# Other instruction orders for three engines of a gated-delta-rule and mixture-of-experts kernel

## The chip, the cores and the metric

One core of a Trainium2 chip. The time is the device time of one launch in microseconds (us); the kernel before takes 1129.57 us (median of 3 runs, 1129.15 to 1129.63).

## The reference

The input is x of 4 x 256 x 256 (batch, sequence, width). It is layer-normalised to xn, and the output is x plus two branches of xn:

```
mixed = silu(causal_conv4(xn @ w_qkv)); q, k (16 heads), v (32 heads), each of 128
q, k = l2norm(q), l2norm(k);  beta = sigmoid(xn @ w_b);  g = -exp(A_log) * softplus(xn @ w_a + dt_bias)
for t in 256 steps:  St *= exp(g_t);  St += k_t (v_t - k_t St) beta_t;  o_t = q_t St
branch 1 = (rmsnorm(o) * norm_weight * silu(xn @ w_z)) @ w_out
branch 2 = top-2 of 8 experts (silu(x w1g) * (x w1u)) @ w2, weighted, plus a shared expert of width 1024
```

## The kernel before, in words

A first block (to about 254 us of the profile) does the layer norm, the router, the shared expert and the routed experts. A second block does the attention branch, one group per key head: 16 groups, each with one key head, two value heads and four batches. The recurrence is done in matrix form: per group 16 triangular blocks of 128 x 128 are built, and inverted, in two stages: GpSimd inverts the 32 x 32 blocks on the diagonal by elimination, and TensorE joins these into larger inverses.

The second block is software-pipelined in iterations b = -2 to 16 (NG is 16). Iteration b does the back part of group b, the front part of group b+1, the first projections of group b+2, and the output projection of group b-1. What each engine does in an iteration, and in which order, is written out by hand as a list of items; an engine does its list strictly in order, and waits inside an item for semaphores of others. ORDER is the list of TensorE, ORDER_A that of ScalarE, ORDER_V that of VectorE (lines 738 to 743); OWN holds lists of their own for iterations -1, 0, 13, 14, 15 and 16. Iterations 1 to 12 use the three general lists. The items:

- P0 to P7: projection of one block of q, k or v (6 matmuls, L1267 to L1269); ScalarE makes the first convolution tap (L1023), VectorE the other three (L1134); S0 to S7 is the Silu behind it (L1031, L1034). P0 to P3 belong to group b+2, P4 to P7 to group b+1. Z0 to Z3: projection and Silu of the gate (L1041). W: ScalarE rounds the next weights (L1015), GpSimd makes their remainder (L962).
- D0 to D3: VectorE scans that make decays of one batch (two TENSOR_TENSOR_SCAN each, L1143, both inputs in SBUF); E0 to E3: ScalarE scales part of them (L1066). SQ: sums of squares of q and k; SK: their root on ScalarE (L1071).
- K0 to K3: TensorE makes the products of keys and queries of one batch (L1308, L1310), and VectorE turns them into rows of the tile nm (4 instructions, L1171). VectorE's K item waits for TensorE's K item and for ScalarE's E item of the same number.
- LA1, LA2, LB1, LB2: TensorE joins the inverted small blocks, ScalarE copies the results (LA1 is L1329 and L1331 on TensorE, L1075 on ScalarE). U1, N21, U2, O: the products with v and the outputs. VT: v transposed (ScalarE L1108).
- SO: sums of squares of the outputs, and their root on ScalarE (L1120). OUT0 to OUT7: the output projection of one tile of rows (L1407), added to the accumulator on VectorE.

Between K3 of iteration b and LA1 of iteration b+1 lies a path through other engines. SyncE's lines of one iteration are, in order: load_weights(b+2), blocks_back(b), blocks_out(b+1), load_decays(b+2), load_w_out(b).

- blocks_out: SyncE waits until VectorE has made all of nm (K3 is the last), writes the diagonal blocks to DRAM in four transfers (L887), waits for these, and reads them back with another layout in two (L892).
- eliminate: GpSimd makes 31 steps of two instructions (L982, L985) and a copy (L988).
- blocks_back: SyncE waits for GpSimd's last instruction, writes the result to DRAM in four transfers (L900, L903), and reads it back in seven (L909, L913); LA1 on TensorE waits for the first two of L909, `te.wait_ge(turned_in, 32 * b + 32)`.
- load_w_out waits until VectorE has done OUT7 (L879), and load_weights stands behind it in SyncE's queue.

TensorE's results go to two rings of PSUM banks: three (pj) for P and Z, five (rg) for all else, given out in the order of TensorE's list; an item waits until the one three (or five) users before it has been read.

Of the kernel before, what the change touches and what calls it, by code (L numbers as in the profile page):

```python
# [58 lines left out]
def build(nc, x, w_heads, w_out, w_b, w_a, dt_bias, A_log, norm_w, router_w, w_up, w_down, out):  # L59
# [6 lines left out]
    with ExitStack() as ctx:  # L66
# [587 lines left out]
        with ExitStack() as c3:  # L654
# [83 lines left out]
            ORDER_A = ("SQ SO P4 E0 Z0 E1 Z1 P5 E2 Z2 W SK S4 LA1 E3 P6 LA2 Z3 S5 LB1 P7 S6 LB2 U1_0 P0 U1_1 S7 P1 S0 P2 "  # L740
                       "U2_0 U2_1 S1 P3 O0 VT0 O1 VT1 S2 O2 O3 VT2 S3 VT3").split()
# [12 lines left out]
            OWN = {
                -1: (
                    ("P4 P5 SQ P6 K0 K1 K2 K3 P7 P0 P1 VT0 VT1 VT2 P2 P3 VT3").split(),
                    ("P4 W SQ E0 E1 SK P5 E2 E3 S4 P6 S5 P7 S6 P0 S7 P1 VT0 S0 P2 S1 VT1 P3 S2 VT2 VT3 S3").split(),
                    ("D0 D1 D2 P4 SQ D3 K0 K1 K2 K3 MIX P5 P6 P7 P0 P1 P2 P3").split(),
                ),
                0: (  # L760
                    ("Z0 Z1 P4 P5 SQ K0 Z2 Z3 P6 K1 K2 K3 LA1 P7 LA2 P0 LB1 P1 LB2 P2 U1_0 U1_1 N21_0 N21_1 U2_0 U2_1 "
                     "VT0 P3 VT1 O0 O1 O2 O3 VT2 VT3").split(),
                    ("SQ Z0 P4 Z1 E0 P5 S4 Z2 W P6 S5 E1 E2 E3 SK LA1 Z3 P7 LA2 LB1 S6 S7 LB2 P0 U1_0 U1_1 P1 S0 U2_0 P2 "
                     "U2_1 S1 P3 VT0 O0 S2 VT1 O1 O2 O3 VT2 S3 VT3").split(),
                    ("D0 D1 D2 P4 P5 SQ D3 K0 K1 K2 K3 P6 P7 P0 N21_0 N21_1 P1 P2 P3 O0 O1 O2 O3").split(),
                ),
                NG - 3: (
                    ("SO P4 Z0 SQ K0 K1 OUT0 Z1 Z2 Z3 OUT1 P5 OUT2 OUT3 LA1 P6 P7 K2 K3 LA2 OUT4 P0 LB1 OUT5 P1 LB2 P2 "
                     "U1_0 OUT6 U1_1 N21_0 N21_1 U2_0 U2_1 OUT7 VT0 P3 O0 O1 VT1 O2 VT2 O3 VT3").split(),
                    ("SQ P4 Z0 SO E0 E1 Z1 Z2 S4 W P5 Z3 S5 E2 P6 LA1 P7 E3 LA2 SK LB1 S6 P0 LB2 U1_0 S7 P1 U1_1 U2_0 S0 "  # L770
                     "P2 S1 U2_1 VT0 O0 P3 S2 VT1 O1 O2 VT2 O3 VT3 S3").split(),
                    ("SO D0 D1 SQ P4 K0 K1 D2 OUT0 P5 OUT1 OUT2 OUT3 D3 K2 K3 P6 P7 OUT4 OUT5 P0 OUT6 N21_0 N21_1 P1 P2 "
                     "OUT7 O0 P3 O1 O2 O3").split(),
                ),
                NG - 2: (
                    ("P4 Z0 SO SQ K0 K1 Z1 K2 OUT0 K3 P5 LA1 P6 OUT1 LA2 OUT2 OUT3 OUT4 LB1 OUT5 OUT6 LB2 P7 Z2 Z3 U1_0 "
                     "OUT7 U1_1 N21_0 N21_1 U2_0 U2_1 VT0 VT1 VT2 O0 O1 O2 O3 VT3").split(),
                    ("P4 E0 SQ SO E1 E2 S4 E3 P5 Z0 Z1 LA1 P6 S5 LA2 LB1 S6 LB2 P7 U1_0 S7 SK U1_1 U2_0 U2_1 Z2 O0 VT0 "
                     "VT1 O1 VT2 Z3 O2 O3 VT3").split(),
                    ("D0 P4 SO D1 SQ D2 K0 K1 D3 K2 K3 OUT0 P5 OUT1 OUT2 P6 OUT3 OUT4 P7 OUT5 OUT6 OUT7 N21_0 N21_1 O0 "  # L780
                     "O1 O2 O3").split(),
                ),
                NG - 1: (
                    ("Z0 Z1 Z2 SO OUT0 OUT1 OUT2 OUT3 LA1 OUT4 LA2 OUT5 LB1 OUT6 OUT7 LB2 Z3 U1_0 U1_1 N21_0 N21_1 U2_0 "
                     "U2_1 O0 O1 O2 O3").split(),
                    ("Z0 SO Z1 LA1 LA2 LB1 Z2 LB2 U1_0 U1_1 U2_0 U2_1 O0 Z3 O1 O2 O3").split(),
                    ("SO OUT0 OUT1 OUT2 OUT3 OUT4 OUT5 OUT6 OUT7 N21_0 N21_1 O0 O1 O2 O3").split(),
                ),
                NG: (
# [668 lines left out]
```

## Time and profile before

| | |
|---|---|
| median of 3 runs | 1129.57 us |
| profiled execution | 1138.18 us, span of its instructions 1136.3 us |
| busy share of the span | TensorE 91%, weight loads 70%, VectorE 71%, ScalarE 56%, GpSimd 46% |
| mean granted clock of TensorE | 0.969 of full |
| iterations 1 to 12 | 50 to 52 us each |

A row of the timeline has the start, the duration, the engine and the line, what is written and read, and in square brackets the idle time of the engine ahead of it and what ended it. Rows of SyncE (SPq) are issues of transfers; when a transfer lands stands in the view of its line.

### The profile page before, as it was taken

What the parts mean: (1) busy time and instruction counts of PE and PEld (TensorE: products, weight loads), DVE (VectorE), ACT (ScalarE), POOL (GpSimd) and SP (SyncE); (2) the same over time, 40 slices, a digit from 0 to 9 for tenths busy, and PEclk for the clock granted to TensorE, in tenths of its full rate; (3) what the DMA queues carried; (4) which work ended last, traced back from release to release, by engine and by line L of the source; (5) the groups of instructions that cost most, each with busy time, mean ns of one, the idle gap of its engine ahead of it and who ended that gap; (6) DMA issues with size and microseconds to landing.
All of it is one profiled execution on the core that took longest, in us unless ns stands there. A gap on an engine that the chain in (4) does not pass through costs nothing.

```text
span 1136.3 us, 22257 instructions
## 1 busy us (share of the span) xinstructions
PE 1037.4 (91%) x8190; PEld 793.7 (70%) x8190; DVE 810.4 (71%) x1469; ACT 635.2 (56%) x1176; POOL 524.6 (46%) x1140
## 2 busy tenths in 40 slices
PE   3979999987579999999999999999999999896987
PEld 3768666654447878786877778786877778684866
DVE  4542222218967988989898888889798888888444
ACT  2412122215548676767767676777766676664542
POOL 3331000007557374745648374755738374635620
PEclk9989999998789999999999999999999999998979
DMA  9930111014332514332342524332341524232121
GB/s 324 383 132 17 33 47 38 24 42 154 111 67 82 119 49 108 72 123 45 112 75 82 120 56 102 72 122 45 113 86 72 119 59 112 60 94 41 33 36 47
DMA packets 183513, 103.16 MB, mean 91 GB/s; under 512 B 155632, under 2 KB 169584, under 8 KB 180080
## 3 DMA queue, kind: packets, MB, share of 16 engines
q1 hardware_dynamic: 181872, 97.55, 31.2%
q0 software_dynamic: 1536, 4.20, 1.1%
q8 instruction: 67, 1.10, 0.4%
q14 instruction: 38, 0.31, 0.1%
HBM read 79.77 MB, written 21.95 MB: 90 GB/s over the span
## 4 chain that ended last, share of the span: by engine, by line
PE 48%; DVE 12%; ACT 6%; POOL 5%; issue 4%; DMA 2%; SPq 0%; DVEq 0%; ACTq 0%; POOLq 0%
PE rg L1407 8%; DVE nm L1171 5%; PE rg L1390 5%; PE rg L1374 5%; PE pj L1267 5%; PE pj L1269 4%; PE pj L1268 4%; DVE conv L1134 3%; PE rg L1382 3%; PE rg L1308 2%; ACT vn L1108 2%; ACT sqk L1060 2%; PE rg L1391 2%; POOL rows L985 2%; POOL rows L982 2%
## 5 line engine op out<-in xcount | busy, mean ns | idle before, releaser
L982 POOL TENSOR_TENSOR rows<-rows,halves 128x126 f32<-128x126 f32 (+22 forms) x496 | 189.3, 382 | 258.0 <-DMA halves<-n_scratch 220.4
L1134 DVE SCALAR_TENSOR_TENSOR conv<-pj,taps,conv 128x510 f32<-128x510 f32 (+2 forms) x384 | 283.6, 743 | 30.3 <-ACT conv L1023 21.1
L985 POOL TENSOR_TENSOR rows<-rows 128x126 f32<-128x126 f32 (+22 forms) x496 | 197.2, 398 | 38.9
L1267 PE MATMUL pj<-xhi,whi 128*128 128x512 f32 x384 | 169.7, 442 | 17.7 <-DVE conv L1134 12.6
L1268 PE MATMUL pj<-xlo,whi 128*128 128x512 f32 x384 | 155.2, 404 | 0.0
L1269 PE MATMUL pj<-xhi,wlo 128*128 128x512 f32 x384 | 155.2, 404 | 0.0
L1171 DVE SCALAR_TENSOR_TENSOR nm<-rg,wneg,eg 128x512 f32<-128x512 f32 (+1 forms) x256 | 139.0, 608 | 14.5 <-PE rg L1310 12.7
L1023 ACT ACTIVATE conv<-pj,taps 128x512 f32<-128x512 f32 x128 | 87.8, 686 | 103.7 <-PE pj L1269 101.4
L1407 PE MATMUL rg<-wo,gated 128*128 128x256 f32 x512 | 132.5, 395 | 0.2 <-DVE nm L1171 0.2
L1267 PEld LDWEIGHTS pj<-xhi,whi 128*128 128x128 f32 x384 | 74.3, 193 | 58.2 <-issue 37.2
L1407 PEld LDWEIGHTS rg<-wo,gated 128*128 128x128 f32 x512 | 95.6, 195 | 16.0 <-issue 2.2
L1143 DVE TENSOR_TENSOR_SCAN eg<-eg,start 128x256 f32<-128x256 f32 x128 | 89.0, 745 | 0.0
L1269 PEld LDWEIGHTS pj<-xhi,wlo 128*128 128x128 f32 x384 | 74.2, 193 | 18.0
L1268 PEld LDWEIGHTS pj<-xlo,whi 128*128 128x128 f32 x384 | 74.7, 195 | 13.7
L1237 DVE SCALAR_TENSOR_TENSOR acc<-rg,fr,acc 128x256 f32<-128x256 f32 x128 | 60.9, 476 | 28.0 <-PE rg L1407 27.5
L1390 PE MATMUL rg<-nm,zz 128*128 128x256 f32 x256 | 77.5, 384 | 1.9 <-ACT zz L1100 0.7
L1108 ACT ACTIVATE vn<-rg,ssk 128x128 f32<-128x128 f32 x256 | 73.1, 385 | 0.1
L990 POOL MEMSET rf<- 128x2048 f32 x1 | 1.8, 1809 | 148.9 <-POOLq L200 148.9
L1215 DVE SCALAR_TENSOR_TENSOR gated<-rg,nwneg,zs 128x512 f32<-128x512 f32 x64 | 46.3, 746 | 31.8 <-ACT sq L1116 16.9
L1100 ACT COPY zz<-rg 128x512 f32<-128x512 f32 x64 | 37.3, 583 | 55.0 <-PE rg L1374 55.0
L1308 PE MATMUL rg<-kq 128*128 128x512 f32 x128 | 67.1, 606 | 0.2 <-DVE nm L1171 0.2
L1374 PEld LDWEIGHTS rg<-vn,rf 128*128 128x128 f32 x512 | 64.0, 191 | 3.8 <-ACT rf L1094 0.4
(197 smaller groups left out, 1999.9 us busy)
## 6 DMA issues: line engine op xcount, KB each, us to landing
eg<-eg_scratch SPq DMA_DIRECT2D x16, 1536.0 KB
...
```

Of the source, the lines that this page charges most:

```text
L982: gp.tensor_tensor(tmp, rb[:, 0:r, t:t + 1].to_broadcast([P, r, w]), nb[:, t:t + 1, t + 1:].to_broadcast([P, r, w]), ALU.mult).then_inc(el ...
L985: gp.tensor_tensor(rb[:, 0:r, t + 1:], rb[:, 0:r, t + 1:], tmp, ALU.add).then_inc(elim, 1)
L1108: ins = a.activation(vn[:, c * BH + 2 * i + r, :], it.bank[item][:, (2 * r + c) * P:(2 * r + c + 1) * P], ACT.Copy, scale=ssk[:, 2 * i + c ...
L1134: v.scalar_tensor_tensor(out=y, in0=it.pbank[item][:, :, 0:S - s], scalar=taps[par][:, piece(j)[0], KS - 1 - s:KS - s], in1=y, op0=ALU.mul ...
L1171: v.scalar_tensor_tensor(out=nm[par][:, bh, lo:lo + 2 * w].rearrange("p (w s) -> p w s", w=2), in0=bank, scalar=wneg[:, 2 * b_ + c, r:r + ...
L1267: te.matmul(bank, whi[par][w], xhi[:, k, cols], start=(k == 0), stop=False)
L1268: te.matmul(bank, whi[par][w], xlo[:, k, cols], start=False, stop=False)
L1269: ins = te.matmul(bank, wlo[par][w], xhi[:, k, cols], start=False, stop=(k == KD - 1))
L1308: te.matmul(bank[:], kq[:, i, 1, 0:P], kq[:, i, :, :].rearrange("p w s -> p (w s)"), start=True, stop=True)
L1374: ins = te.matmul(bank[:, q * P:(q + 1) * P], rf[:, 2 * m + c, :], vn[:, c * BH + m, :], start=True, stop=True)
L1390: te.matmul(bank[:, r * S:(r + 1) * S], zz[:, s, :], nm[odd][:, s, 0:S], start=True, stop=False)
L1407: ins = te.matmul(bank[:, r * D:(r + 1) * D], gated[:, r, t * P:(t + 1) * P], wo[:, r, :], start=True, stop=True)
```

## The change

The three general lists and the lists of iterations -1, 0, 13, 14 and 15 are replaced; the items themselves, the set of items in each list, SyncE's and GpSimd's program and every transfer stay as they are: no line of SyncE is in the diff, and SyncE issues the same transfers before and after (GpSimd issues 32 indirect ones, before and after). Iterations 0 and 14 have K3 ahead of LA1 in TensorE's list before and after, and iteration 15 has no K item; their lists are left out below.

```diff
-            ORDER = ("SO P4 Z0 SQ Z1 K0 K1 OUT0 Z2 P5 Z3 K2 OUT1 OUT2 P6 P7 LA1 K3 LA2 OUT3 OUT4 LB1 OUT5 LB2 P0 OUT6 "
-                     "U1_0 U1_1 N21_0 N21_1 P1 U2_0 P2 P3 U2_1 VT0 OUT7 O0 VT1 O1 O2 O3 VT2 VT3").split()
-            ORDER_A = ("SQ SO P4 E0 Z0 E1 Z1 P5 E2 Z2 W SK S4 LA1 E3 P6 LA2 Z3 S5 LB1 P7 S6 LB2 U1_0 P0 U1_1 S7 P1 S0 P2 "
-                       "U2_0 U2_1 S1 P3 O0 VT0 O1 VT1 S2 O2 O3 VT2 S3 VT3").split()
-            ORDER_V = ("SO D0 D1 SQ P4 K0 D2 OUT0 K1 P5 OUT1 K2 D3 OUT2 K3 P6 OUT3 OUT4 OUT5 P7 OUT6 N21_0 P0 N21_1 P1 "
-                       "P2 OUT7 P3 O0 O1 O2 O3").split()
+            ORDER = ("Z0 SO P4 Z1 SQ K0 OUT0 Z2 K1 P5 Z3 P6 OUT1 OUT2 LA1 K2 K3 P7 LA2 OUT3 OUT4 LB1 P0 LB2 OUT5 OUT6 "
+                     "U1_0 U1_1 N21_0 N21_1 OUT7 U2_0 P1 U2_1 P2 VT0 VT1 O0 O1 P3 O2 VT2 O3 VT3").split()
+            ORDER_A = ("SQ Z0 P4 Z1 E0 E1 SO P5 SK Z2 W LA1 S4 E2 E3 P6 LA2 Z3 S5 LB1 LB2 S6 P7 U1_0 U1_1 P0 S7 U2_0 P1 "
+                       "U2_1 S0 P2 VT0 VT1 O0 O1 S1 P3 O2 VT2 S2 O3 S3 VT3").split()
+            ORDER_V = ("D0 SO D1 P4 SQ OUT0 K0 K1 D2 P5 OUT1 OUT2 D3 K2 K3 P6 OUT3 OUT4 OUT5 OUT6 P7 N21_0 N21_1 OUT7 P0 "
+                       "P1 P2 O0 O1 P3 O2 O3").split()
...
                 -1: (
-                    ("P4 P5 SQ P6 K0 K1 K2 K3 P7 P0 P1 VT0 VT1 VT2 P2 P3 VT3").split(),
-                    ("P4 W SQ E0 E1 SK P5 E2 E3 S4 P6 S5 P7 S6 P0 S7 P1 VT0 S0 P2 S1 VT1 P3 S2 VT2 VT3 S3").split(),
-                    ("D0 D1 D2 P4 SQ D3 K0 K1 K2 K3 MIX P5 P6 P7 P0 P1 P2 P3").split(),
+                    ("P4 P5 SQ K0 K1 P6 K2 P7 K3 P0 P1 P2 VT0 VT1 VT2 P3 VT3").split(),
+                    ("P4 SQ W E0 E1 SK P5 S4 E2 E3 P6 S5 P7 S6 P0 S7 P1 VT0 S0 P2 VT1 S1 P3 VT2 S2 S3 VT3").split(),
+                    ("D0 D1 D2 D3 SQ P4 K0 K1 K2 K3 MIX P5 P6 P7 P0 P1 P2 P3").split(),
...
                 NG - 3: (
-                    ("SO P4 Z0 SQ K0 K1 OUT0 Z1 Z2 Z3 OUT1 P5 OUT2 OUT3 LA1 P6 P7 K2 K3 LA2 OUT4 P0 LB1 OUT5 P1 LB2 P2 "
...
-                    ("SQ P4 Z0 SO E0 E1 Z1 Z2 S4 W P5 Z3 S5 E2 P6 LA1 P7 E3 LA2 SK LB1 S6 P0 LB2 U1_0 S7 P1 U1_1 U2_0 S0 "
...
-                    ("SO D0 D1 SQ P4 K0 K1 D2 OUT0 P5 OUT1 OUT2 OUT3 D3 K2 K3 P6 P7 OUT4 OUT5 P0 OUT6 N21_0 N21_1 P1 P2 "
...
+                    ("P4 P5 SO SQ Z0 Z1 K0 K1 OUT0 Z2 Z3 P6 OUT1 OUT2 P7 LA1 K2 K3 LA2 P0 OUT3 LB1 OUT4 OUT5 LB2 P1 U1_0 "
...
+                    ("P4 SQ E0 P5 Z0 Z1 SO E1 S4 S5 Z2 W E2 Z3 LA1 P6 E3 LA2 LB1 S6 P7 P0 LB2 SK U1_0 U1_1 S7 S0 P1 U2_0 "
...
+                    ("D0 P4 P5 SO SQ D1 D2 K0 D3 K1 OUT0 OUT1 OUT2 K2 K3 P6 OUT3 OUT4 P7 OUT5 P0 N21_0 N21_1 P1 P2 OUT6 "
```

## Rows read from the trace of the kernel before

**Rows 1.** Page, part 1: TensorE's busy time, share of the span, instructions.
```profile
PE 1037.4 (91%) x8190; PEld 793.7 (70%) x8190; DVE 810.4 (71%) x1469; ACT 635.2 (56%) x1176; POOL 524.6 (46%) x1140
```

**Rows 2.** Stretch, length, busy time of each engine, granted clock, DMA share, GB/s.
```profile
379.30:990.10 610.80, 591.85 (x5461) 466.84 (x5460) 538.41 (x949) 429.85 (x815) 358.34 (x819) 1.00 0.35 88
```

**Rows 3.** Timeline, TensorE: first matmul of LA1, iterations 1, 6, 7, 13.
```profile
379.34 0.21 PE L1329 MATMUL rg<-halves,nm 32*32 32x32 f32 x1
...
633.07 0.21 PE L1329 MATMUL rg<-halves,nm 32*32 32x32 f32 x1
...
683.96 0.21 PE L1329 MATMUL rg<-halves,nm 32*32 32x32 f32 x1
...
990.15 0.18 PE L1329 MATMUL rg<-halves,nm 32*32 32x32 f32 x1 [3.65 <-issue]
```

**Rows 4.** Timeline, VectorE: K3 of iteration 6.
```profile
635.79 2.19 DVE L1171 SCALAR_TENSOR_TENSOR nm<-rg,wneg,eg 128x512 f32<-128x512 f32 x4 [0.18 <-PE rg L1310]
```

**Rows 5.** Timeline, SyncE's issues: blocks_out of iteration 6, blocks_back of iteration 7.
```profile
638.01 2.54 SPq L887 DMA_DIRECT2D n_scratch<-nm  x4
642.16 1.13 SPq L892 DMA_DIRECT2D halves<-n_scratch  x2
...
677.43 1.20 SPq L900 DMA_DIRECT2D rt_scratch<-halves  x2
...
680.88 0.77 SPq L909 DMA_DIRECT2D p<-rt_scratch  x1
```

**Rows 6.** Line L909: its transfers, from issue to landing.
```profile
DMA to landing us min/median/max: 2.5/2.9/4.3
```

**Rows 7.** Timeline, GpSimd: first and last of eliminations ahead of iterations 7 and 13.
```profile
647.07 0.24 POOL L982 TENSOR_TENSOR rows<-rows,halves 128x31 f32<-128x31 f32 x1 [13.49 <-DMA halves<-n_scratch]
...
676.27 1.14 POOL L988 COPY halves<-rows 128x512 f32<-128x512 f32 x1
...
953.89 0.24 POOL L982 TENSOR_TENSOR rows<-rows,halves 128x31 f32<-128x31 f32 x1 [13.96 <-DMA halves<-n_scratch]
...
982.32 1.11 POOL L988 COPY halves<-rows 128x512 f32<-128x512 f32 x1
```

**Rows 8.** Timeline, ScalarE in iteration 6: S4, then LA1 and E3.
```profile
631.91 0.64 ACT L1034 ACTIVATE vT<-conv 128x512 f32<-128x512 f32 x1
...
634.32 0.62 ACT L1075 COPY p<-rg 128x512 f32<-128x512 f32 x1 [1.77 <-PE rg L1331]
634.82 0.69 ACT L1066 ACTIVATE eg<-eg 128x128 f32<-128x128 f32 x2
```

**Rows 9.** Timeline: D2 of iteration 7 on VectorE, GpSimd beside it and undisturbed.
```profile
674.92 1.26 DVE L1143 TENSOR_TENSOR_SCAN eg<-eg,start 128x256 f32<-128x256 f32 x2
...
674.91 0.71 POOL L982 TENSOR_TENSOR rows<-rows,halves 128x16 f32<-128x16 f32 x1
...
1085.24 0.22 POOL L982 TENSOR_TENSOR rows<-rows,halves 128x16 f32<-128x16 f32 x1
```

**Rows 10.** ScalarE's table loads ahead of SK, by form.
```profile
L1071 ACT ACT_TABLE_LOAD x16 | 20.5, 1283 | 0.3
```

**Rows 11.** Timeline, VectorE: K0, then K1 to K3 of iteration -1.
```profile
276.60 2.19 DVE L1171 SCALAR_TENSOR_TENSOR nm<-rg,wneg,eg 128x512 f32<-128x512 f32 x4 [1.79 <-issue]
279.37 6.39 DVE L1171 SCALAR_TENSOR_TENSOR nm<-rg,wneg,eg 128x512 f32<-128x512 f32 x12 [0.58 <-PE rg L1310]
```

**Rows 12.** Timeline, VectorE: K2 and K3 of iteration 13.
```profile
997.21 4.29 DVE L1171 SCALAR_TENSOR_TENSOR nm<-rg,wneg,eg 128x512 f32<-128x512 f32 x8 [5.34 <-PE rg L1310]
```

**Rows 13.** Busy time by stretch (columns as in Rows 2): around LA1, iterations 5, 13.
```profile
581.00:583.00 2.00, 0.79 (x9) 0.33 (x9) 2.00 (x5) 0.21 (x1) 1.10 (x4) 1.00 0.82 88
583.00:586.00 3.00, 3.00 (x110) 2.15 (x113) 1.55 (x4) 1.77 (x4) 0.00 (x0) 1.00 0.69 96
...
987.00:991.00 4.00, 0.85 (x54) 0.88 (x55) 3.86 (x9) 1.22 (x3) 1.57 (x4) 1.00 0.86 106
991.00:994.00 3.00, 3.00 (x30) 2.42 (x24) 0.88 (x2) 0.22 (x1) 0.00 (x0) 0.64 0.43 62
```

More of the change, by code:

```diff
@@ L755, in build @@
                 -1: (
-                    ("P4 P5 SQ P6 K0 K1 K2 K3 P7 P0 P1 VT0 VT1 VT2 P2 P3 VT3").split(),
-                    ("P4 W SQ E0 E1 SK P5 E2 E3 S4 P6 S5 P7 S6 P0 S7 P1 VT0 S0 P2 S1 VT1 P3 S2 VT2 VT3 S3").split(),
-                    ("D0 D1 D2 P4 SQ D3 K0 K1 K2 K3 MIX P5 P6 P7 P0 P1 P2 P3").split(),
-                ),
-                0: (
[L761 to L765, printed above, removed]
+                    ("P4 P5 SQ K0 K1 P6 K2 P7 K3 P0 P1 P2 VT0 VT1 VT2 P3 VT3").split(),
@@ new lines, in build @@
+                    ("P4 SQ W E0 E1 SK P5 S4 E2 E3 P6 S5 P7 S6 P0 S7 P1 VT0 S0 P2 VT1 S1 P3 VT2 S2 S3 VT3").split(),
+                    ("D0 D1 D2 D3 SQ P4 K0 K1 K2 K3 MIX P5 P6 P7 P0 P1 P2 P3").split(),
+                ),
+                0: (
+                    ("Z0 Z1 P4 P5 SQ K0 Z2 K1 Z3 K2 P6 P7 K3 LA1 LA2 P0 LB1 P1 LB2 P2 U1_0 U1_1 N21_0 N21_1 U2_0 U2_1 P3 "
+                     "O0 VT0 O1 VT1 O2 O3 VT2 VT3").split(),
+                    ("Z0 P4 E0 SQ P5 S4 E1 Z1 SK E2 Z2 E3 W P6 LA1 Z3 LA2 S5 P7 LB1 S6 P0 LB2 S7 P1 U1_0 U1_1 S0 P2 U2_0 "
+                     "U2_1 S1 P3 O0 VT0 O1 S2 O2 VT1 O3 VT2 S3 VT3").split(),
+                    ("D0 D1 P4 D2 P5 SQ K0 D3 K1 K2 K3 P6 P7 P0 N21_0 N21_1 P1 P2 O0 P3 O1 O2 O3").split(),
@@ L766, in build @@
                 ),
                 NG - 3: (
-                    ("SO P4 Z0 SQ K0 K1 OUT0 Z1 Z2 Z3 OUT1 P5 OUT2 OUT3 LA1 P6 P7 K2 K3 LA2 OUT4 P0 LB1 OUT5 P1 LB2 P2 "
-                     "U1_0 OUT6 U1_1 N21_0 N21_1 U2_0 U2_1 OUT7 VT0 P3 O0 O1 VT1 O2 VT2 O3 VT3").split(),
-                    ("SQ P4 Z0 SO E0 E1 Z1 Z2 S4 W P5 Z3 S5 E2 P6 LA1 P7 E3 LA2 SK LB1 S6 P0 LB2 U1_0 S7 P1 U1_1 U2_0 S0 "
-                     "P2 S1 U2_1 VT0 O0 P3 S2 VT1 O1 O2 VT2 O3 VT3 S3").split(),
-                    ("SO D0 D1 SQ P4 K0 K1 D2 OUT0 P5 OUT1 OUT2 OUT3 D3 K2 K3 P6 P7 OUT4 OUT5 P0 OUT6 N21_0 N21_1 P1 P2 "
-                     "OUT7 O0 P3 O1 O2 O3").split(),
+                    ("P4 P5 SO SQ Z0 Z1 K0 K1 OUT0 Z2 Z3 P6 OUT1 OUT2 P7 LA1 K2 K3 LA2 P0 OUT3 LB1 OUT4 OUT5 LB2 P1 U1_0 "
+                     "U1_1 N21_0 P2 N21_1 U2_0 P3 U2_1 VT0 OUT6 VT1 O0 O1 OUT7 O2 VT2 O3 VT3").split(),
@@ L774, in build @@
+                    ("P4 SQ E0 P5 Z0 Z1 SO E1 S4 S5 Z2 W E2 Z3 LA1 P6 E3 LA2 LB1 S6 P7 P0 LB2 SK U1_0 U1_1 S7 S0 P1 U2_0 "
+                     "P2 U2_1 VT0 S1 P3 O0 VT1 O1 O2 VT2 O3 S2 VT3 S3").split(),
+                    ("D0 P4 P5 SO SQ D1 D2 K0 D3 K1 OUT0 OUT1 OUT2 K2 K3 P6 OUT3 OUT4 P7 OUT5 P0 N21_0 N21_1 P1 P2 OUT6 "
+                     "P3 O0 O1 OUT7 O2 O3").split(),
                 ),
                 NG - 2: (
-                    ("P4 Z0 SO SQ K0 K1 Z1 K2 OUT0 K3 P5 LA1 P6 OUT1 LA2 OUT2 OUT3 OUT4 LB1 OUT5 OUT6 LB2 P7 Z2 Z3 U1_0 "
-                     "OUT7 U1_1 N21_0 N21_1 U2_0 U2_1 VT0 VT1 VT2 O0 O1 O2 O3 VT3").split(),
@@ L778, in build @@
-                    ("P4 E0 SQ SO E1 E2 S4 E3 P5 Z0 Z1 LA1 P6 S5 LA2 LB1 S6 LB2 P7 U1_0 S7 SK U1_1 U2_0 U2_1 Z2 O0 VT0 "
-                     "VT1 O1 VT2 Z3 O2 O3 VT3").split(),
-                    ("D0 P4 SO D1 SQ D2 K0 K1 D3 K2 K3 OUT0 P5 OUT1 OUT2 P6 OUT3 OUT4 P7 OUT5 OUT6 OUT7 N21_0 N21_1 O0 "
+                    ("P4 SO SQ Z0 Z1 K0 P5 K1 Z2 K2 K3 P6 LA1 LA2 OUT0 OUT1 OUT2 OUT3 OUT4 LB1 P7 LB2 U1_0 OUT5 OUT6 "
+                     "U1_1 N21_0 N21_1 OUT7 Z3 U2_0 U2_1 O0 VT0 VT1 O1 VT2 O2 VT3 O3").split(),
@@ L781, in build @@
+                    ("P4 SQ E0 Z0 Z1 P5 E1 SO E2 S4 E3 LA1 LA2 P6 Z2 S5 LB1 P7 LB2 S6 U1_0 U1_1 U2_0 S7 U2_1 Z3 O0 SK "
+                     "VT0 VT1 O1 VT2 O2 O3 VT3").split(),
+                    ("D0 P4 D1 SO SQ D2 K0 D3 K1 K2 K3 P5 OUT0 OUT1 OUT2 OUT3 P6 OUT4 OUT5 OUT6 P7 N21_0 N21_1 OUT7 O0 "
                      "O1 O2 O3").split(),
@@ L783, in build @@
                 NG - 1: (
-                    ("Z0 Z1 Z2 SO OUT0 OUT1 OUT2 OUT3 LA1 OUT4 LA2 OUT5 LB1 OUT6 OUT7 LB2 Z3 U1_0 U1_1 N21_0 N21_1 U2_0 "
+                    ("Z0 SO OUT0 OUT1 OUT2 OUT3 OUT4 OUT5 Z1 OUT6 LA1 OUT7 LA2 Z2 LB1 Z3 LB2 U1_0 U1_1 N21_0 N21_1 U2_0 "
                      "U2_1 O0 O1 O2 O3").split(),
-                    ("Z0 SO Z1 LA1 LA2 LB1 Z2 LB2 U1_0 U1_1 U2_0 U2_1 O0 Z3 O1 O2 O3").split(),
+                    ("SO Z0 Z1 LA1 LA2 LB1 LB2 U1_0 Z2 U1_1 Z3 U2_0 U2_1 O0 O1 O2 O3").split(),
                     ("SO OUT0 OUT1 OUT2 OUT3 OUT4 OUT5 OUT6 OUT7 N21_0 N21_1 O0 O1 O2 O3").split(),
```

## The prediction

> **What bounds the kernel now.** The page's busy shares come first [rows 1]: TensorE at 91%, nothing else over 71%, so TensorE looks like the bound. The stretch of the twelve regular periods (LA1 of iteration 1 to LA1 of iteration 13) shows that it is nearly, and not quite, so [rows 2]: 610.80 / 12 = 50.90 us a period, of which TensorE works 591.85 / 12 = 49.32, at full clock; 1.58 us a period are idle. What else has a period of 50.9? I followed, in the timeline, the one path that leads from an iteration into the next through other engines:
>
> - LA1 of iteration 6 starts at 633.07 [rows 3], and VectorE ends K3 of the same iteration at 635.79 + 2.19 = 637.98 [rows 4]: **4.91 us after LA1**. K3 stands behind LA1 in TensorE's list, and the reader is to see that it waited for TensorE (the bracket).
> - SyncE writes the blocks from 638.01 and reads them back from 642.16 [rows 5]; GpSimd begins at 647.07, after a wait for that transfer, and ends at 676.27 + 1.14 = 677.41, 30.34 us [rows 7].
> - SyncE issues the way back from 677.43, the last transfer that LA1 needs at 680.88 [rows 5]; with the median landing of 2.9 us [rows 6] it is there at 683.8. LA1 of iteration 7 starts at 683.96 [rows 3].
>
> So 633.07 to 683.96 is a closed loop of 50.89 us without slack: 4.91 from LA1 to K3, and 45.98 from K3 to the next LA1. TensorE's 49.3 us of work fit in beneath it. The number to find is what the new lists make of this loop.
>
> **The change part by part.** No instruction is added or removed but ScalarE's table loads, and no transfer changes its issuer. The profiled execution is taken as the base (1138.18 us, span 1136.3, so 1.9 around it); the median of the runs, 1129.57, is 8.6 us below it. If all of that lay in the twelve loops it would be 0.72 us each, and a loop of 50.2 would still be above TensorE's 49.3, so I add differences to the median unchanged.
>
> *From LA1 to K3, iterations 1 to 12.* Before, K2 and E2 stood ahead of LA1; only K3 and E3 were behind it. Now TensorE has LA1, K2, K3 and ScalarE has LA1, S4, E2, E3: whoever waits for the landing now holds back two batches of nm, not one, and with them S4. ScalarE's copy starts 634.32 - 633.07 = 1.25 after LA1, the next item 0.50 later, S4 takes 0.64 and E2 0.69 [rows 8]: 1.25 + 0.50 + 0.64 + 0.69 = 3.1 us. TensorE's K2 is ready sooner: in iteration 6 its K3, directly behind LA1, was ready at 635.79 - 0.07, 2.7 after LA1, so E2 decides. Two batches on VectorE at 2.15 each (8 instructions in 4.29 [rows 12]) end 3.1 + 4.3 = 7.4 us after LA1, in place of 4.91: **+2.5 us a loop, 12 x 2.5 = +30**. Bounds: 2.7 + 4.3 = 7.0 (+2.1) if TensorE decides, 8.0 (+3.1) if E2 and E3 come half a microsecond later; the nearest row is ScalarE's, hence 7.4. VectorE is free in time: what stands ahead of K2 in its list (D0 to D3, SO, SQ, P4, P5, OUT0 to OUT2, K0, K1) is the work that stood ahead of K3 before, less K2.
>
> *Elimination beside the scans.* GpSimd slows while VectorE scans: beside D2 a step on 16 elements took 0.71 us, undisturbed 0.22 [rows 9]. In the new list D2 comes behind OUT0, K0 and K1, by my estimate 2 us after GpSimd's last step (behind the items ahead of it in the list); D0 and D1 stay beside it. The elimination ahead of iteration 13, whose D2 also came too late to touch it, took 982.32 + 1.11 - 953.89 = 29.54 against 30.34 [rows 7]; over all twelve I take 0.7: **12 x -0.7 = -8.4**. Bounds: 0 if D2 still meets it, 12 x -0.8 = -9.6.
>
> By the Trainium skill (SBUF — State Buffer, section Who interferes with whom) a VectorE instruction with two SBUF inputs contends with a GpSimd instruction that reads SBUF, and "the other fully blocks". Were GpSimd stopped for all of D2, 1.26 us [rows 9], 12 x -1.26 = -15.1 would stand in place of -8.4; the elimination's two lengths show about half, and I go by these.
>
> *Start.* In iteration -1 VectorE idled 1.79 us ahead of K0 and 0.58 ahead of K1 [rows 11]. There ScalarE now squares ahead of W, TensorE makes K0 ahead of P6, and D3 goes ahead of SQ, so the nm of group 0 is done earlier, and with it the loop of group 0: **-2.0** (0 to -2.4).
>
> *Iteration 13.* Before, P6 and P7 stood between LA1 and K2, at a lowered clock: K3 ended at 997.21 + 4.29 = 1001.50, 11.35 us after LA1 at 990.15 [rows 3, 12]. Now K2 is directly behind, E2 ahead: 2.7 + 4.3 = 7.0, so **-4.4** (0 to -5).
>
> *Iterations 0 and 14* have K3 ahead of LA1 before and after, and 15 has none: 0, with +-2 for their other moves.
>
> *At no cost.* OUT7 goes ahead of P0, P1 and P2 on VectorE, so SyncE's load of w_out and, behind it, of the next weights go out earlier; both fall in GpSimd's 30 us, in which SyncE has nothing else of the loop. W and GpSimd's remainder move by an estimated 1 us (the table load), inside GpSimd's idle 13.49 us [rows 7]. SO and SK now share one table load of 1.28 us [rows 10], and the load back to Silu falls ahead of Z2. The gate projection Z2 is thereby read late, and P6, which takes its bank, waits an estimated 1.4 us; behind it on TensorE stand OUT1, OUT2 and LA1. 49.3 + 1.4 = 50.7 is under the new loop of 50.9 + 2.5 - 0.7 = 52.7, so the loop hides it with 2 us to spare. Without that cover all above 2 us would be added to each period.
>
> Sum: 30 - 8.4 - 2.0 - 4.4 = **+15.2 us**; 1129.6 + 15.2 = 1144.8, forecast 1145.
>
> **Rivals.**
>
> *TensorE sets the period, and the landing only coincides.* For it: 91% busy [rows 1], and in iterations 6 and 7 LA1 starts without an idle bracket [rows 3]. Against it: twelve periods with 1.58 us idle in each. If the way from K3 to LA1 could shrink by the 1.8 us that the new lists add to it, the period would be TensorE's 49.3 to 50.7, that is -1.6 to -0.2 over twelve, -19 to -2; with -2.0 and -4.4, 1104 to 1121, faster. It decides if LA1 to K3 plus the way back closes under 50.4.
>
> *The clock falls.* TensorE now stands before LA1, by 52.7 - 49.3 = 3.4 us a period, divided between P6 and LA1. Ahead of LA1 in iteration 13 it idled 3.65 us, and the clock after it was 0.64 of full, between the levels of 2.4 and 1.2 GHz; in iteration 5, idle 1.2 us ahead of LA1, it stayed at 1.00 [rows 3, 13]. At the lower level K2 and K3 would take twice their 1.4 us on TensorE (2.7 less LA1's 1.25), so that K3's products, not E2, decide: some +1.5 a loop, 12 x 1.5 = +18, 1163. The idle time is in two parts, with OUT1 and OUT2 between: against it. The Trainium skill (TensorE: Matmul & The Clock Gate, section HAM oscillation — how this bites in real kernels) describes just such kernels that wait in each pass and begin each burst slowly.
>
> *GpSimd is stopped for the whole of a scan.* D2 would then cost it 1.26 us [rows 9], and its leaving brings 12 x -1.26; against it stand the two lengths in rows 7. 30 - 15.1 - 2.0 - 4.4 = +8.5, 1138.
>
> *The gains eat the loss*: K2 ready at 7.0, -9.6, -2.4, -5 and -2 of the outer iterations: 12 x 2.1 = 25.2 - 19 = +6, 1136; to reach no change the way back would have to be 0.5 us shorter in each loop as well. That the change does nothing can't be: the path from LA1 to K3 is rewritten in its order.
>
> **How the numbers follow.** Forecast 1145 (1139 to 1152): 0.63. TensorE bound: 0.09. Clock: 0.10. Whole scans: 0.08. Gains eat the loss: 0.10, half of it within 0.2% of 1129.6 (2.3 us, about what a measurement of this kernel can tell from no change). Faster 0.09; same 0.05; slower 0.86. The range leaves out the TensorE case, the clock case and little more: 1133 to 1157, which also takes in the bounds of the loop's term (25 to 37) and of the scans.
>
> **What would show it.** The period from LA1 to LA1 at 52.7 with about 3 us of TensorE idle, most of it ahead of LA1 and P6; K3 ending 7.4 after LA1, VectorE's K2 waiting for ScalarE's E2; the elimination at 29.5; from K3 to LA1 45.3. Iteration 13 with K3 7.0 after LA1. The forecast is wrong if LA1 starts well after its landing, if K2 ends before LA1, if the elimination keeps 30.3 us (then 1153), or if the granted clock falls beneath 1.00 between LA1 and P7.

## The result, and the profile after

| | median | runs | ratio to the kernel before (95%) |
|---|---|---|---|
| before, same chip | 1129.36 us | 1128.35 to 1129.63 (4) | 1 |
| after | 1146.12 us | 1142.53 to 1156.25 (4) | 1.0166 (1.0130 to 1.0201) |
| forecast | 1145 us | range 1133 to 1157 | |

The change costs 16.8 us. Where they lie is read from the starts of LA1 in three profiled executions: the one shown ahead, a second one of the kernel before (the last of the runs below), and the one of after. The last two columns are after less each of them.

| stretch | before | before, second | after | forecast | after - before | after - second |
|---|---|---|---|---|---|---|
| start to first issue of the second block | 253.5 | 242.2 | 242.4 | 0 | -11.1 | +0.2 |
| to LA1 of iteration 0 | 78.3 | 76.7 | 75.7 | -2.0 | -2.6 | -1.0 |
| LA1 of 0 to LA1 of 1 | 47.5 | 47.8 | 45.8 | 0 | -1.8 | -2.1 |
| LA1 of 1 to LA1 of 13 | 610.8 | 612.8 | 638.8 | +21.6 | +28.0 | +25.9 |
| LA1 of 13 to LA1 of 14 | 58.1 | 59.6 | 54.0 | -4.4 | -4.1 | -5.6 |
| LA1 of 14 to LA1 of 15 | 45.5 | 43.7 | 46.0 | 0 | +0.5 | +2.3 |
| LA1 of 15 to the end | 42.6 | 41.2 | 38.0 | 0 | -4.6 | -3.2 |

The first line is the first block, which the change does not touch: 11 us of the profile shown of before belong to that one execution. Without this line the sums are +15.4 and +16.4.

The page's first part after (compare [rows 1]): ScalarE is busy 33 us less, by 26 table loads of 1.28 us that went, and the time is longer all the same.

```profile
PE 1034.5 (91%) x8190; PEld 787.2 (69%) x8190; DVE 808.1 (71%) x1469; ACT 602.3 (53%) x1150; POOL 521.0 (46%) x1140
```

The table loads ahead of SK, from the view of line L1071 (compare [rows 10]): 4 in place of 16.

```profile
L1071 ACT ACT_TABLE_LOAD  x4: 1283/1283/1283, 260.3 to 1085.7; - x4
```

The twelve regular periods (columns of [rows 2]): 638.70 / 12 = 53.2 us a period, TensorE busy 603.22 / 12 = 50.3 of it, so idle for 3.0, and the clock at 0.98 where it was 1.00.

```profile
363.90:1002.60 638.70, 603.22 (x5478) 470.31 (x5479) 543.83 (x952) 403.86 (x796) 356.59 (x818) 0.98 0.33 84
```

TensorE's timeline: the stall at P6 in iteration 5 (it is 1.4 us in each of iterations 1 to 12), and the first matmul of LA1 in iterations 5 and 6 (compare [rows 3]; 575.34 to 627.76 is a period of 52.4).

```profile
570.29 0.50 PE L1267 MATMUL pj<-xhi,whi 128*128 128x512 f32 x1 [1.39 <-ACT zs L1041]
...
575.34 0.18 PE L1329 MATMUL rg<-halves,nm 32*32 32x32 f32 x1 [1.66 <-issue]
...
627.76 0.18 PE L1329 MATMUL rg<-halves,nm 32*32 32x32 f32 x1 [1.81 <-issue]
```

What LA1 of iteration 6 waited for stands in SyncE's timeline, with the times to landing of the two transfers of L909 that are issued there (compare [rows 5] and [rows 6]). The later one, issued at 624.47, lands 3.2 us on, at 627.67, and LA1 starts 0.09 us behind it. So it does in all of iterations 1 to 12: the loop sets when LA1 starts.

```profile
624.47 0.78 SPq L909 DMA_DIRECT2D p<-rt_scratch  x1
...
DMA to landing us min/median/max: 2.9/3.0/3.2
```

VectorE's timeline: K2 and K3 (8 instructions of nm) of iterations 5, 6 and 13 (compare [rows 4] and [rows 12]).

```profile
578.40 4.29 DVE L1171 SCALAR_TENSOR_TENSOR nm<-rg,wneg,eg 128x512 f32<-128x512 f32 x8 [2.15 <-ACT eg L1066]
...
631.87 4.29 DVE L1171 SCALAR_TENSOR_TENSOR nm<-rg,wneg,eg 128x512 f32<-128x512 f32 x8 [3.35 <-PE rg L1310]
...
1006.22 4.30 DVE L1171 SCALAR_TENSOR_TENSOR nm<-rg,wneg,eg 128x512 f32<-128x512 f32 x8 [3.27 <-PE rg L1310]
```

In iteration 5 K3 ends at 578.40 + 4.29 = 582.69, 7.35 after LA1, and the bracket says that K2 waited for ScalarE's E2. In iteration 6 it ends 8.4 after LA1, and the bracket names TensorE. ScalarE in iteration 5 (compare [rows 8]): copy, S4, then E2 and E3 in one row.

```profile
576.58 0.62 ACT L1075 COPY p<-rg 128x512 f32<-128x512 f32 x1 [4.97 <-PE rg L1331]
577.09 0.63 ACT L1034 ACTIVATE vT<-conv 128x512 f32<-128x512 f32 x1
577.61 1.27 ACT L1066 ACTIVATE eg<-eg 128x128 f32<-128x128 f32 x4
```

The way back, GpSimd's first and last instruction ahead of iteration 6 (compare [rows 7]): 619.89 + 1.14 - 591.38 = 29.65 us. D2 on VectorE comes just behind it (compare [rows 9]). From K3 to LA1 it is 627.76 - 582.69 = 45.07.

```profile
591.38 0.24 POOL L982 TENSOR_TENSOR rows<-rows,halves 128x31 f32<-128x31 f32 x1 [15.31 <-DMA halves<-n_scratch]
...
619.89 1.14 POOL L988 COPY halves<-rows 128x512 f32<-128x512 f32 x1
```

```profile
621.18 1.26 DVE L1143 TENSOR_TENSOR_SCAN eg<-eg,start 128x256 f32<-128x256 f32 x2
```

The clock: the stretches ahead of LA1 and behind it in iterations 6 and 8 (columns of [rows 13]; the clock is the third number from the end; 1.00 is 2.4 GHz and 0.50 is 1.2).

```profile
622.00:627.50 5.50, 3.39 (x14) 2.56 (x14) 4.87 (x9) 1.87 (x2) 3.49 (x2) 1.00 0.80 132
627.50:632.00 4.50, 4.24 (x69) 2.97 (x70) 1.15 (x3) 2.86 (x7) 0.72 (x3) 0.65 0.45 62
730.00:735.50 5.50, 3.39 (x14) 2.56 (x14) 4.87 (x10) 2.18 (x3) 3.40 (x2) 1.00 0.80 132
735.50:740.00 4.50, 4.31 (x75) 3.14 (x76) 2.59 (x4) 2.87 (x7) 0.99 (x4) 1.00 0.44 61
```

Ahead of LA1 the two are nearly alike (1.81 and 1.42 us idle); behind it the clock was 0.65 in iteration 6 and 1.00 in iteration 8. In the 4.5 us behind LA1 the clock was below 1.00 in six of the twelve (2, 6, 7, 9, 11, 12: 0.54 to 0.68); there the bracket of VectorE's K2 names TensorE, and K3 ends 7.9 to 9.4 after LA1. In the other six it stays at 1.00, the bracket names E2, and K3 ends 7.35 after LA1. The mean of twelve is 7.90.

VectorE in iteration -1 (compare [rows 11]): K0 to K3 are one row of 16 instructions without a bracket, so no idle time is left ahead of K0 and K1.

```profile
263.53 8.53 DVE L1171 SCALAR_TENSOR_TENSOR nm<-rg,wneg,eg 128x512 f32<-128x512 f32 x16
```

The end, from LA1 of iteration 15, before:

```profile
1093.70:1136.30 42.60, 35.52 (x366) 29.18 (x366) 16.57 (x34) 12.03 (x20) 0.00 (x0) 0.83 0.14 38
```

and after, with a higher clock and 6.9 us less busy time for about as many matmuls:

```profile
1102.50:1140.50 38.00, 28.61 (x360) 23.91 (x360) 13.67 (x28) 11.87 (x20) 0.00 (x0) 0.96 0.16 43
```

### The profile page after: what moved, and what is told of

Same layout as the page of the kernel before. It is cut to its first block, busy times and chain, and to the rows that moved or that the text cites. A ratio compares the mean times of both kernels' runs of the same rounds, so it can differ in the third digit from the quotient of the medians.

```text
span 1140.5 us, 22231 instructions
## 1 busy us (share of the span) xinstructions
PE 1034.5 (91%) x8190; PEld 787.2 (69%) x8190; DVE 808.1 (71%) x1469; ACT 602.3 (53%) x1150; POOL 521.0 (46%) x1140
## 4 chain that ended last, share of the span: by engine, by line
PE 63%; issue 5%; ACT 4%; DVE 3%; POOL 2%; DMA 1%; SPq 0%; ACTq 0%; DVEq 0%; POOLq 0%
PE rg L1407 10%; PE pj L1267 7%; PE pj L1268 6%; PE pj L1269 6%; PE rg L1308 5%; PE rg L1374 5%; PE rg L1390 5%; PE rg L1382 3%; PE rg L1391 2%; PE rg L1310 2%; PE rg L1318 2%; PE rg L1353 2%; PE rg L1329 1%; PE rg L1362 1%; DVE nm L1171 1%
## 5 line engine op out<-in xcount | busy, mean ns | idle before, releaser
L982 POOL TENSOR_TENSOR rows<-rows,halves 128x126 f32<-128x126 f32 (+22 forms) x496 | 186.4, 376 | 275.2 <-DMA halves<-n_scratch 237.6
L985 POOL TENSOR_TENSOR rows<-rows 128x126 f32<-128x126 f32 (+22 forms) x496 | 194.2, 392 | 38.9
L1267 PE MATMUL pj<-xhi,whi 128*128 128x512 f32 x384 | 173.1, 451 | 33.4 <-ACT zs L1041 17.1
L1407 PE MATMUL rg<-wo,gated 128*128 128x256 f32 x512 | 127.7, 390 | 0.0
L1407 PEld LDWEIGHTS rg<-wo,gated 128*128 128x128 f32 x512 | 95.2, 193 | 15.2 <-issue 1.7
L1237 DVE SCALAR_TENSOR_TENSOR acc<-rg,fr,acc 128x256 f32<-128x256 f32 x128 | 61.3, 479 | 48.8 <-PE rg L1407 48.0
L1143 DVE TENSOR_TENSOR_SCAN eg<-eg,start 128x256 f32<-128x256 f32 x128 | 91.9, 761 | 0.5
L1308 PE MATMUL rg<-kq 128*128 128x512 f32 x128 | 79.2, 704 | 0.0
L1390 PE MATMUL rg<-nm,zz 128*128 128x256 f32 x256 | 76.7, 381 | 1.7 <-ACT zz L1100 1.5
L1374 PE MATMUL rg<-vn,rf 128*128 128x128 f32 x512 | 65.0, 276 | 2.5 <-ACT rf L1094 2.5
L1240 DVE SCALAR_TENSOR_TENSOR acc<-rg,fr,acc 128x256 f32<-128x256 f32 x128 | 61.9, 484 | 4.5
```

What stands on the lines that cost most here:

```text
L982: gp.tensor_tensor(tmp, rb[:, 0:r, t:t + 1].to_broadcast([P, r, w]), nb[:, t:t + 1, t + 1:].to_broadcast([P, r, w]), ALU.mult).then_inc(el ...
L985: gp.tensor_tensor(rb[:, 0:r, t + 1:], rb[:, 0:r, t + 1:], tmp, ALU.add).then_inc(elim, 1)
L1143: v.tensor_tensor_scan(decay, decay, start[:, 0:S], 0.0, ALU.mult, ALU.add).then_inc(decay_made, 1)
L1267: te.matmul(bank, whi[par][w], xhi[:, k, cols], start=(k == 0), stop=False)
L1308: te.matmul(bank[:], kq[:, i, 1, 0:P], kq[:, i, :, :].rearrange("p w s -> p (w s)"), start=True, stop=True)
L1374: ins = te.matmul(bank[:, q * P:(q + 1) * P], rf[:, 2 * m + c, :], vn[:, c * BH + m, :], start=True, stop=True)
```

## The experiments

"Period" is the twelve periods from LA1 of 1 to LA1 of 13, divided by 12, in the run's profile. "TensorE" is its busy time in one period. The last column is the time from the start of LA1 to the end of K3, as the mean of iterations 1 to 12. Each ratio is to runs of the kernel before on the same chip as the run. "From P4 to P4" below is from the start of that item on TensorE in one iteration to its start in the next. The diffs show the parts of the lists that differ, not whole lines.

| kernel | ratio to before (95%) | period | TensorE | K3 after LA1, mean |
|---|---|---|---|---|
| before | 1 | 50.9 | 49.3 | 4.9 |
| after | 1.0166 (1.0130 to 1.0201) | 53.2 | 50.3 | 7.9 |
| 1: after, K2 ahead on two engines | 1.0066 (1.0029 to 1.0102) | 52.4 | 49.6 | 6.3 |
| 2: before, K2 behind LA1 | 1.0268 (1.0203 to 1.0334) | 53.8 | 50.8 | 7.9 |
| 3: only the other iterations' lists | 0.9932 (0.9905 to 0.9959) | 51.2 | 49.6 | 5.0 |
| 4: only the general lists | 1.0272 (1.0213 to 1.0332) | 53.9 | 50.3 | 8.0 |
| 5: after, P7 ahead of LA1 | 1.0203 (1.0164 to 1.0241) | 53.4 | 50.1 | 8.0 |
| 6: after, Z2 early | 1.0274 (1.0223 to 1.0324) | 54.2 | 51.0 | 8.5 |
| 7: after, 28 elimination steps | 0.9888 (0.9845 to 0.9931) | 51.1 | 49.4 | 7.4 |
| 8: before, 28 elimination steps | 0.9861 (0.9824 to 0.9898) | 50.1 | 49.3 | 5.1 |
| 9: 1, and K2 ahead on VectorE | 1.0047 (1.0025 to 1.0070) | 51.9 | 49.4 | 5.6 |
| 10: 9, and Z2 early | 0.9921 (0.9893 to 0.9949) | 51.0 | 49.2 | 5.6 |
| 11: 3, and D2 behind K1 | 0.9908 (0.9875 to 0.9942) | 50.9 | 49.7 | 5.4 |

**1. K2 back ahead of LA1, in the kernel after.**

```diff
 ORDER
-  OUT1 OUT2 LA1 K2 K3 P7
+  OUT1 K2 OUT2 LA1 K3 P7
 ORDER_A
-  W LA1 S4 E2 E3
+  W E2 LA1 S4 E3
```

> The kernel after, with K2 put back ahead of LA1 in iterations 1 to 12: TensorE's general list has K2 between OUT1 and OUT2, ScalarE's has E2 ahead of LA1; VectorE's list is untouched. Loop theory: only K3 and E3 are then behind the landing, K3 ends about 5.5 us after LA1 in place of 7.3, the loop is 5.5 + 45.2 = 50.7, TensorE's own 49.3 + 1.4 is as long, so the period falls from 53.2 to about 50.8 and the time by some 12 x 2.4 = 29 us, to 1114 to 1122. If TensorE's order as a whole, the wait of P6 or the outer iterations made the kernel slower: no change, 1140 to 1148.

It gained 1%, some 11 us of the 29 that were expected. The loop was relieved (K3 5.7 to 6.7 after LA1), but from P4 to P4 the iterations take 52.2 us in ten of eleven cases, and in five of the twelve LA1 starts 0.6 to 3.7 us after its landing: something else has become the bound. TensorE's timeline of K3 in iteration 8 shows part of it, a wait for a bank that VectorE's K2 has still to read:

```profile
738.13 1.12 PE L1308 MATMUL rg<-kq 128*128 128x512 f32 x2
...
740.04 0.70 PE L1310 MATMUL rg<-kq 128*128 128x256 f32 x2 [0.79 <-DVE nm L1171]
```

**2. K2 behind LA1, in the kernel before** (all three engines, nothing else changed).

```diff
 ORDER
-  Z3 K2 OUT1 OUT2 P6 P7 LA1 K3
+  Z3 OUT1 OUT2 P6 P7 LA1 K2 K3
 ORDER_A
-  P5 E2 Z2 W SK S4 LA1 E3
+  P5 Z2 W SK S4 LA1 E2 E3
 ORDER_V
-  OUT1 K2 D3 OUT2 K3
+  OUT1 D3 OUT2 K2 K3
```

> The kernel before, with K2 moved behind LA1 in iterations 1 to 12 on all three engines (K2 and E2 directly behind LA1, VectorE's K2 directly ahead of K3), all else as before. Loop theory: K3 ends 7.0 us after LA1 (LA1, copy, E2, two batches of nm) in place of 4.9, the way back stays at 46.0 since D2 still meets the elimination, period 53.0: 12 x 2.1 = +25, 1150 to 1160 with the clock falling in some periods. If it is not the loop: within 5 us of 1129.

As expected, but for the size: the period grew by 2.9 us and not by 2.1. This one move costs as much as all the general lists (run 4). Here too the clock fell behind LA1 in six of twelve iterations; in the other six K3 ends 7.0 after LA1, as worked out.

**3 and 4. The two halves of the change**: the kernel before with only the new lists of the other iterations, and with only the new general lists.

> General lists of before, with the lists of iterations -1, 0, 13, 14 and 15 of after. Theory: the outer iterations alone give -2.6 (start), -4.1 (LA1 of 13 to LA1 of 14) and -4.6 (end), as the two traces have them: -9 to -12 us, 1117 to 1121. If the gains at the ends depend on the general lists: nearer 1129.

> General lists of after, with the lists of iterations -1, 0, 13, 14 and 15 of before. Theory: the loops alone cost 12 x 2.3 = +28, 1153 to 1163; this run and the one with the outer lists alone add up to the whole change (+17). If the parts are not independent, the sum misses by over 5 us.

The general lists cost 2.7%, as expected; the others gain 0.7%, 8 us, just less than the expected 9 to 12. The sum, +2.0%, is above the whole change's +1.7%, within the intervals.

**5. P7 ahead of LA1.**

```diff
 ORDER
-  OUT1 OUT2 LA1 K2 K3 P7 LA2
+  OUT1 OUT2 P7 LA1 K2 K3 LA2
```

> The changed kernel with one edit: in the general iteration's TensorE list P7 (1.6 us of matmuls) stands ahead of LA1 instead of behind K3, so that TensorE has work while the loop's landing is awaited; the scalar and vector lists stay, and nothing is taken from the way from LA1 to K3. Theory (the loop's way LA1 to K3 carries the whole cost of 7.4 us; what lies above it in single loops is the granted clock that falls after TensorE's idle time of some 3.3 us): the idle time ahead of LA1 shrinks from 1.4 to 1.9 us to about 0.2, the granted clock stays up in the windows in which it fell, LA1 to K3 is 7.3 to 7.5 in all 12 loops, the period 52.3 to 52.7, the time 1134 to 1140 and the runs lie closer together than the changed kernel's 1142 to 1156. Rival (the fall of the clock does not come from this idle time): LA1 to K3 stays at 7.4 to 9.3 from loop to loop, and the time at 1142 to 1150.

The rival's figures came (K3 7.35 to 9.4 after LA1, 1148.7 us), but they do not speak for it: the idle time ahead of LA1, which was to go, did not shrink (0.7 to 2.8 us in iterations 2 to 12), and the clock fell in six of twelve. The expectation itself was wrong: from LA1 to LA1 TensorE has the same work, wherever P7 stands, and the loop sets when LA1 may start; so the idle time of a period stays what it was. An order can place the idle time of a closed loop, and not fill it. On the clock this run says nothing.

**6. Z2 ahead of P5 on ScalarE**, which takes away TensorE's stall at P6.

```diff
 ORDER_A
-  SO P5 SK Z2 W LA1
+  SO SK Z2 P5 W LA1
```

> The changed kernel with one edit: in the general iteration's scalar list Z2 stands ahead of P5 instead of behind SK, so that P6 on TensorE no longer waits 1.4 us for its bank. Theory (the closed loop sets the period, TensorE is idle in any case): the 1.4 us at P6 goes, the idle time ahead of LA1 grows by as much, to about 3 us, the period stays at 52.6 to 53.4 and the time within 5 us of the changed kernel's, 1140 to 1150. Rival (TensorE's own list with its stall sets the period): 12 loops x 1.4 us less, 1126 to 1131.

The stall went, and the kernel became slower, by more than the theory's 5 us (+1.1%, the intervals don't overlap). The 1.4 us went to LA1, where TensorE now idled 1.5 to 5.9 us in one piece (iterations 2 to 12), and the clock fell in nine of twelve iterations. Ahead of LA1 and behind it, iterations 6 and 8:

```profile
628.60:632.20 3.60, 0.04 (x3) 0.06 (x3) 3.27 (x7) 0.00 (x0) 2.74 (x4) 0.91 0.91 116
632.20:636.70 4.50, 4.50 (x68) 3.27 (x69) 0.00 (x0) 2.57 (x7) 0.00 (x0) 0.50 0.41 55
738.80:741.70 2.90, 0.02 (x2) 0.05 (x3) 2.83 (x7) 0.00 (x0) 2.71 (x4) 1.00 0.90 110
741.70:746.00 4.30, 4.30 (x75) 3.11 (x76) 1.69 (x3) 2.87 (x7) 0.00 (x0) 1.00 0.43 59
```

After 3.6 us of idle time K3 came 9.1 us after LA1 at a clock of 0.50, after 2.9 us 7.35 at 1.00. Of the 0.9 us that a period grew, 0.65 lie between LA1 and K3. So the loop sets the period, not TensorE, and what the loop leaves idle costs the clock.

**7 and 8. The loop shorter by three elimination steps**, in both kernels.

```diff
-            NELIM = 2 * (C32 - 1) + 4
+            NELIM = 2 * (C32 - 4) + 4
...
-                    for t in range(C32 - 1):
+                    for t in range(C32 - 4):
```

> The changed kernel with the last 3 of the 31 elimination steps left out, so that what the elimination yields is not the reference's; of the loop's time about 3 x 2 x 0.33 = 1.9 us goes, of TensorE's work nothing. Theory (the loop sets the period with some 3.3 us of idle time at TensorE): all of it is gained in each of the 12 loops of the general iterations and in the others that wait for the landing, the period 51.2 to 51.5, the time 24 us less than the changed kernel's, 1116 to 1124. Rival (TensorE's own list, with the stall at P6, is at or within 1 us of the period): at most 12 us less, 1133 or more.

> The kernel before with the same 3 elimination steps left out (again not the reference's result), 1.9 us less of the loop. Its TensorE has about 1.0 to 1.3 us idle in a period of 50.9. Theory (the loop sets its period too, with TensorE's own list at about 49.6 to 49.9 close below): 1.0 to 1.3 us of the 1.9 is gained per loop, then TensorE sets the period: 1112 to 1118, some 10 us less gain than the changed kernel has from the same edit. Rival (TensorE sets the period of the kernel before already): 1126 to 1130. Rival (TensorE is not near): 24 us less, 1105.

The pair tells the bounds apart. The kernel before gains 1.4%, the kernel after 2.8%, from the same three steps. The kernel before gains less although its elimination shrank by more: from 30.2 to 27.8 us, against 29.7 to 27.8. In 8 TensorE is at its own limit: in eleven of the twelve LA1 starts 0.4 to 4.6 us after its landing, and the period is 50.1. So the loop of before stood only 0.8 us above TensorE's own list. (The time, 1110.4 us, is just below the expected range; the kernel before took 1124.2 on that chip.) In 7 it is 50.5 to 50.8 from P4 to P4 in nine of eleven cases, TensorE's work with the stall at P6, and the clock fell behind LA1 in only one. One period of 7:

```profile
703.70:754.20 50.50, 49.12 (x459) 38.60 (x457) 45.01 (x80) 33.46 (x67) 26.84 (x60) 1.00 0.35 89
```

The gain of 7 is above the expected 24 us (2.8% is 31), by the clock and by the outer iterations, which wait for the same landing.

**9. K2 ahead on VectorE too** (the edit against run 1).

```diff
 ORDER_V
-  OUT1 OUT2 D3 K2 K3
+  OUT1 D3 K2 K3 OUT2
 ORDER_A
-  LA1 S4 E3
+  LA1 E3 S4
```

> The changed kernel with K2 ahead of LA1 on all three engines: as in the experiment that moved it on TensorE and ScalarE, and now VectorE's list takes D3, K2 and K3 ahead of OUT2, with E3 right behind LA1 on ScalarE. There the period had stood at 52.2 in nearly every loop although LA1 was often not waiting for its landing. Theory (what held it at 52.2 was VectorE: OUT2 there waits for TensorE's OUT2, D3 and K2 stand behind it, and K3's bank on TensorE waits for K2): LA1 to K3 falls to 4.7 to 5.3 us, the loop to 50.0 to 50.4, and TensorE's own list with its 1.4 us stall at P6, 50.5, sets the period: 12 x 1.7 = 20 us less than that experiment, ratio to the kernel before 0.985 to 0.992. Rival (TensorE's own list alone stands at 52.2 with K2 there): LA1 to K3 falls, LA1 starts later by as much, the period stays at 52.0 to 52.2, the ratio at 1.004 to 1.008.

The theory fell, the rival held. From P4 to P4 it is 52.0 in all eleven cases, LA1 starts up to 5.0 us after its landing, and TensorE's idle time, (623.20 - 592.74) / 12 = 2.5 us, is three waits inside its own list: 1.4 at P6, 0.45 in K3 and 0.75 at OUT3. VectorE's D3 and GpSimd's instruction beside it show why K3 still waited:

```profile
730.87 2.47 DVE L1143 TENSOR_TENSOR_SCAN eg<-eg,start 128x256 f32<-128x256 f32 x2
```

```profile
728.78 3.44 POOL L962 TENSOR_TENSOR wlo<-wraw,whi 128x1536 fp32r<-128x1536 f32 x1 [2.10 <-ACT whi L1015]
```

D3 took 2.47 us in place of 1.26: moved forward, it met GpSimd's remainder of the weights, which runs to 732.22, and K2 came 1.2 us later. It is so in all twelve iterations. The Trainium skill (SBUF — State Buffer, section Who interferes with whom) says that a VectorE instruction with two SBUF inputs contends with a GpSimd instruction that reads SBUF, and that the order of issue decides who blocks. This row agrees with it: the instruction that came second was the one that grew.

**10. Run 9 with Z2 early as in run 6.**

> The kernel of the run before with Z2 ahead of P5 on ScalarE as well, which takes the 1.4 us at P6 from TensorE. If TensorE's own list sets the period at 50.5 by then, the period falls to the loop's 50.0 to 50.3, 3 to 6 us less than the run before; if the loop sets it, nothing. A version that beats both kernels in either case: ratio 0.980 to 0.992.

It beats both kernels, with more than the 3 to 6 us: 13 us less than run 9, as 52.0 from P4 to P4 became 50.9 in ten of eleven cases. The same edit that cost 1.1% in run 6 gains 1.3% here, since TensorE's list sets the period once the loop is out of the way.

**11. The other way to a better kernel**: run 3 with D2 out of the elimination.

```diff
 ORDER_V
-  K0 D2 OUT0 K1 P5
+  K0 OUT0 K1 D2 P5
 ORDER
-  K2 OUT1 OUT2
+  OUT1 K2 OUT2
```

> The kernel before's general lists with the changed kernel's lists for the other iterations (0.993 of the time of before), and with D2 behind K1 on VectorE and OUT1 ahead of K2 on TensorE, so that D2's scan no longer runs beside the elimination. Theory: the elimination is 0.6 to 0.8 us shorter and the loop falls from 51.0 to 50.3, TensorE's own list stands at 50.1 to 50.4: 12 x 0.6 = 7 us less, ratio 0.985 to 0.989. Rival (the scan's cost returns elsewhere, or K2 is now late for TensorE): 0.992 or more.

It beats both kernels, but can't be told from run 3, and its ratio lies between the two that were expected. The elimination is 29.4 to 29.7 us, as the theory said; K3 came 4.9 to 5.8 us after LA1 in place of 4.9, with D3 (2.13 us in iteration 8) now beside GpSimd's L962, as in run 9. The rival's half is right: of the 0.7 us that the elimination gained, 0.4 returned there.

**12. The kernel before once more.**

> The kernel before once more, for its profile. In the profile of before the second block's first issue is at 253.5 us; in those of the changed kernel and its variants at 242 to 245, and the first block's code is the same in all. If that was the one execution: 242 to 245 here and a span of 1116 to 1130. If the kernel before has it always: 253 to 254.

SyncE's first issue of the second block, here:

```profile
242.16 0.32 SPq L874 DMA_DIRECT2D eg<-eg_scratch  x1
```

and in the profile shown ahead:

```profile
253.51 0.32 SPq L874 DMA_DIRECT2D eg<-eg_scratch  x1
```

The 11 us belong to one execution, as the first case of the expectation had it. Why it was longer there is open.

## Why the prediction was right, and where two sizes were not

The mechanism is shown: K2 behind LA1 lengthens a closed loop that sets the period (runs 2, 4, 7, 8), and the other iterations' lists give some of it back (run 3). By its steps, against the profile of before:

- *From LA1 to K3, +30.* In the six iterations at full clock 7.35, as worked out, with E2 deciding: 12 x (7.35 - 4.93) = +29.0. But in the other six the clock fell, and there K2's products on TensorE decide: 12 x (7.90 - 7.35) = **+6.6 more**. The prediction named a clock beneath 1.00 between LA1 and P7 as a sign that it is wrong, and in half of the iterations that sign came. It had the fall as a rival with all twelve falling (+18), and weighed against it that the idle time is split between P6 and LA1. Half of the iterations fell in spite of the split; joined into one piece (run 6), nine did. The spread of after's four runs, 14 us where the four of before have 1.3, could come from a number of falls that differs from run to run. No run shows that, and the kernel before itself spread by 13 us in 25 runs on another chip.
- *Elimination, -8.4.* The pair 30.34 and 29.65 flatters it. Ahead of iterations 2 to 12 the mean went from 30.22 to 29.64, and ahead of iteration 13 the elimination grew from 29.54 to 30.22; over all twelve that is -5.8. The 0.7 of the working came from one of the longest and the shortest, and the shortest was itself one of the twelve. The whole way from K3 to LA1 went from 45.97 to 45.34 in the mean, 12 x -0.63 = -7.6; most of the rest, 12 x -0.16, lies between K3 and GpSimd's first step, and no run shows why.
- *Start, -2.0*: -2.6 and -1.0 against the two profiles of before. *Iteration 13, -4.4*: -4.1 and -5.6. But K3 came there 7.9 after LA1 and not 7.0, with the clock at 0.70 and K2 waiting for TensorE.
- *The other iterations, 0 +-2*: -5.9 against the profile shown (-3.0 against the second). This is the second mis-sized term. Most of it is the end, where the clock was 0.83 before and 0.96 after; the working had looked there for moved items, not for the clock. The second profile of before has 0.90 there, and run 3, with after's lists, 0.96.
- *At no cost*: P6's stall is 1.4 us in each iteration, and it is hidden while the loop sets the period (run 6); it is not where the loop is shorter (run 10). The table loads that went, 33 us of ScalarE's time, show in no term; no run takes them alone.
- *The rivals that fell.* TensorE does not set the period after: LA1 starts 0.09 us behind its landing in all twelve iterations, and a shorter loop gave 2.8% (run 7). GpSimd was not stopped for the whole of a scan: with D2 out of its way it gained 0.6 us in the mean, not 1.26.

So +15.2 came out as 29.0 + 6.6 - 7.6 - 2.6 - 4.1 - 5.9 = +15.4. The forecast is as near as it is by luck, because the two misses have opposite signs. The profiled execution's 8.6 us over the median, for which the prediction asked what they would mean in the loops, lay in the first block; its sum did not depend on that.
